# k stacks of the first seven batches loaded through ScalarE's queue, and ScalarE's copies moved within a step

**Trace summary.** One profiled execution on the slowest core, in us unless ns is written; L12 is line 12 of the kernel. 1 busy time (PEld: TensorE's weight loads), 2 busy tenths in 40 slices (PEclk: granted clock), 3 DMA queues, 4 the chain that ended last, 5 costly groups with the idle time before them and its releaser, 6 DMA issues. The chain is left out here.

```text
span 1014.6 us, 22177 instructions
## 1 busy us (share of the span) xinstructions
PE 890.4 (88%) x6666; PEld 720.9 (71%) x6666; DVE 657.9 (65%) x2119; ACT 615.9 (61%) x1414; POOL 404.6 (40%) x405
## 2 busy tenths in 40 slices
PE   7388798898998998999989986468999999999996
PEld 3165476675675666666656764368999999999996
DVE  3297487777867867767777775534665656666553
ACT  2176577677677767767777772224655555555553
POOL 4043222322322412503423025325767657667445
PEclk9699899999999999999999999569999999999999
DMA  5977784766647746846845713965867857755453
GB/s 180 187 136 220 148 160 111 177 145 133 200 99 145 208 99 138 219 103 141 239 77 148 190 58 102 290 205 154 212 151 182 208 112 199 180 135 146 94 95 53
DMA packets 97697, 156.68 MB, mean 154 GB/s; under 512 B 12900, under 2 KB 58725, under 8 KB 96734
## 3 DMA queue, kind: packets, MB, share of 16 engines
q1 hardware_dynamic: 79582, 122.03, 48.5%
q0 software_dynamic: 16768, 31.77, 13.7%
q10 hardware_dynamic: 1280, 2.10, 1.5%
HBM read 104.23 MB, written 64.43 MB: 166 GB/s over the span
## 5 line engine op out<-in xcount | busy, mean ns | idle before, releaser
L822 ACT ACTIVATE probs<-s_bank,neg_max 128x512 f32<-128x512 f32 (+3 forms) x512 | 257.4, 543 | 102.0 <-DVE neg_max L1136 96.6
L1136 DVE CUSTOM_DVE_ANT_0 s_bank<-s_bank,bias_w 128x512 f32<-128x512 f32 (+3 forms) x512 | 240.7, 510 | 28.2 <-PE s_bank L639 27.5
L660 PE MATMUL t_bank<-ident,probs 128*128 128x128 f32 x1280 | 209.4, 278 | 17.8 <-DVE probs_t L1145 10.2
L639 PE MATMUL s_bank<-k_st,q_st 128*128 128x512 f32 (+3 forms) x512 | 173.7, 382 | 37.2 <-DMA k_st<-qk_d 19.3
L660 PEld LDWEIGHTS t_bank<-ident,probs 128*128 128x128 f32 x1280 | 145.3, 142 | 53.0 <-DVE probs_t L1145 19.9
L1434 PE MATMUL s_bank<-x_hi,w_hi 128*128 128x256 f32 x560 | 158.7, 283 | 1.5 <-DVE x_lo L1546 1.5
L1434 PE MATMUL s_bank<-x_lo,w_hi 128*128 128x256 f32 x560 | 159.2, 284 | 0.0
L1434 PE MATMUL s_bank<-x_hi,w_lo 128*128 128x256 f32 x560 | 158.7, 283 | 0.0
L831 ACT COPY probs_t<-t_bank 128x512 f32<-128x512 f32 (+1 forms) x256 | 124.7, 487 | 49.0 <-PE t_bank L660 48.8
L639 PEld LDWEIGHTS s_bank<-k_st,q_st 128*128 128x128 f32 x512 | 88.6, 193 | 81.8 <-issue 42.2
L1601 POOL DMA_INDIRECT out_x<-y_sb,goal x70 | 110.3, 1575 | 39.1 <-issue 19.8
(11 more groups left out here) (208 smaller groups left out, 1624.5 us busy)
## 6 DMA issues: line engine op xcount, KB each, us to landing
q_st<-qk_d SPq DMA_DIRECT2D x128, 128.0 KB
k_st<-qk_d SPq DMA_DIRECT2D x112, 128.0 KB, 4.5
rows_d<-pad_d SPq DMA_DIRECT2D x24, 521.0 KB, 6.3
raw<-in_w_all SPq DMA_DIRECT2D x48, 256.0 KB, 3.2
tile_m<-rows_d SPq DMA_DIRECT2D x35, 265.0 KB, 3.3
tile_x<-rows_d SPq DMA_DIRECT2D x36, 256.0 KB, 3.3
qk_d<-part_hi SPq DMA_DIRECT2D x32, 256.0 KB, 6.1
qk_d<-part_lo SPq DMA_DIRECT2D x32, 256.0 KB, 6.3
```

Source lines behind the costliest of these rows:

```text
L639: mm = pe.matmul(s_bank[n % 4][:, col:col + w], q_st[m][:, hl, j * P:(j + 1) * P], k_st[m][:, hl // 2, 0:w], start=True, stop=True)
L660: mm = pe.transpose(t_bank[n % 2][:, col:col + P], probs[h % 4][:, src:src + P], k.ident[:])
L822: nc.scalar.activation(probs[i % 4][:, P_AT[j]:P_AT[j] + w], s_bank[(3 * i + slot) % 4][:, col:col + w], ACT.Exp, bias=neg_max[:, i % 4, j ...
L1136: v.tensor_tensor_reduce(s, s, k.bias_w[:, i, T - w:T], -1.0, BIG, ALU.add, ALU.min, neg_max[:, i % 4, j:j + 1]).then_inc(biased, 1)
```

**Old kernel.**

| | before |
|---|---|
| median of 3 runs (lowest to highest) | 1014.32 us (1006.84 to 1016.55) |
| profiled execution, its span | 1016.66 us, 1014.6 us |
| PE busy | 890.4 us (88%) |
| DVE, ACT, POOL busy | 657.9, 615.9, 404.6 us |
| k_st loads from SyncE: number, median from issue to landing | 112, 4.5 us |
| k_st loads from ScalarE: number, median from issue to landing | 16, 9.3 us |
| qk_d stores (high, low part), median from issue to landing | 6.1, 6.3 us |

**Reference program.**

```python
h = _layernorm(x, axis=-1) * (1 + ca) + sa
qkv = h @ W_attn + b_attn
q, k, v = jnp.split(qkv, 3, axis=-1)          # each to (B, H, T, D)
att = jnp.einsum('bhtd,bhsd->bhts', q, k) * (1.0 / math.sqrt(D))
att = jnp.where(causal, att + rel_bias, -jnp.inf)
y = jnp.einsum('bhts,bhsd->bhtd', jax.nn.softmax(att, axis=-1), v)
x = x + ga * (y @ W_proj + b_proj)
x = x + gb * ffn(_layernorm(x) * (1 + cb) + sb)   # the experts, a later stage
```

**Modification.** Three things. The k stacks of the next batch, which ScalarE already issued in the first batch, are issued by ScalarE in the six loop batches too, two at the end of each of steps 11 to 14; SyncE keeps q, q1 and k1. The k and k1 stacks are loaded in the order 4 to 7, 0 to 3, so partitions 64 to 127 come first; q keeps its order. In each step ScalarE's copy of the finished sums and its reads of short aux tasks stand before the exponentials of slot 1 instead of behind them.

```diff
+    STACK_ORDER = ((0, 1, 2, 3, 4, 5, 6, 7), (4, 5, 6, 7, 0, 1, 2, 3))
     def load_stack(eng, kind, b, name, j):
...
-        if j == 0:
+        if j == STACK_ORDER[i][0]:
             eng.wait_ge(stored[i], 32 * nth_part(kind, b, name))
...
                     if name in ("q1", "k1", "q", "k"):
                         store_parts(kind, b, name)
-                        if kind != "first" or name in ("q1", "k1"):
-                            for j in range(8):
+                        if name == "q" and kind != "first" or name in ("q1", "k1"):
+                            for j in STACK_ORDER[0 if name[0] == "q" else 1]:
                                 load_stack(sp, kind, b, name, j)
-                        elif name == "k":
-                            for j in range(8):
+                        elif name == "k" and kind == "first":
+                            for j in STACK_ORDER[0]:
                                 load_stack(sp, kind, b, "q", j)
...
                 if kind != "end":
                     exps(kind, b, i, (0,))
+                if part and part[2] == len(PV_PARTS) - 1:
+                    copy_sums(kind, b, i, *part[:2])
                 if turned:
                     copy_transposed(kind, *turned, 1)
+                for name in reads_of(kind, i, 0):
+                    task(kind, b, name)
                 if kind == "first" and i in (2, 4):
                     copy_bias(3 + i, flip_late)
                 if kind != "end":
                     exps(kind, b, i, (1,))
-                if part and part[2] == len(PV_PARTS) - 1:
-                    copy_sums(kind, b, i, *part[:2])
-                for name in reads_of(kind, i, 0):
-                    task(kind, b, name)
...
-                if kind == "first" and 11 <= i < 15:
-                    for j in range(2 * (i - 11), 2 * (i - 10)):
+                if kind in ("first", "loop") and 11 <= i < 15:
+                    for j in STACK_ORDER[1][2 * (i - 11):2 * (i - 10)]:
                         load_stack(act, kind, b, "k", j)
```

More of the change, by code:

```diff
@@ L863, in _ @@
             copy_bias(f, flip_act)
-        for j in range(8):
+        for j in STACK_ORDER[1]:
             load_stack(act, "pro", 0, "k", j)
```

**Effect.** Slower: a run takes 2.6% more time than it did.

The changed kernel takes 1037.84 us (median of 4 runs, 1033.7 to 1046.43) against 1012.87 us before: ratio 1.0261, 95% interval 1.0213 to 1.031. It is slower by 25.0 us. The profiled execution has a span of 1034.3 us, before 1014.6 us.

What follows compares the result with a forecast made beforehand. The prediction took TensorE to bound the attention stage, with the path through the next batch's k stacks. From 1014 us, 42 for late loads less 5 for moved copies gave about 1051 us, range 1028 to 1074.

Steps and rivals of the forecast that it cites:

- ScalarE stalls about 3.3 us a batch behind the store: End of step 11, fourth loop batch: ScalarE waits from about 316.1 to 319.4 us for the k store, 3.3 us.
- the loss falls at the batch's boundary, where the stacks land 7 us too late, 42 us in six batches: Next batch's k stacks: last issue at 331 to 332 us, landing about 336, 7 us late; six loop batches cost 42.
- 23 had been forecast: Fourth loop batch: SyncE stores k at 312.97 us, last k load lands at about 336 us.
- a wait of 6.6 us as the model: First batch already loads through ScalarE: last load issued at 104.53 us, TensorE waited 6.6 us near that boundary.
- the forecast 7: Loop batch boundary: the last k load lands 7 us after TensorE wants it.
- the moved copies give back 5 us: ScalarE's copies ahead of slot 1 cut waits such as 5.7 us for y_un; net of later exponentials, 5 us.
- The sum, 42 lost and 5 won: Whole kernel: 1014 + 42 for late k stacks - 5 for moved copies, about 1051 us.

Runs made afterwards that it cites:

- the three faster runs: Kernel before with only the loop batches' k loads moved to ScalarE, two each at the ends of steps 11 to 14: 1046.27 us over four runs, ratio 1.0308.

**Why the direction was right and its place was not.**

**Main cause.** The change lost 25.0 us mainly because ScalarE, which makes the exponentials, was given a DMA wait in its instruction stream. Ahead of its first k load, in step 11 of each of six loop batches, it has to wait for the store of k, which landed 4.1 us later in the batch that was read (322.81 to 326.93 us); with the two issues behind the wait ScalarE stood idle for 5.04 us there, and for 26.8 us in the six batches. The next exponential had its row maximum at 321.58 us and started at 327.84 us; TensorE, out of free score banks, paused 4.02 us and then ran at half clock for about 5 us. With that wait put alone into the changed kernel with the loop batches' loads of k given back to SyncE, the time rose from 1009.85 to 1031.62 us, 21.8 of the 28.0 us that moving the loads costs (1037.84 - 1009.85). With SyncE storing k ahead of q's loads, so that the wait vanished while the loads stayed on ScalarE, 15.9 of the 28.0 us came back (1021.9 us); with the loads issued four each at the ends of steps 12 and 13, when the store had nearly landed, 14.0 us (1023.8 us). So the standstill is 50 to 78% of the loss, by which way it is put in or taken out; both ways of taking it out bring a cost of their own.

The Trainium skill, "PSUM — Partial Sum Buffer", section "Engine vs sequencer instructions", says that ScalarE's queue is strictly first in, first out. The trace agrees: an exponential whose input was ready stood behind a wait and two issues that had nothing to do with it, while ScalarE was idle for 5.04 us.

**Predicted: ScalarE stalls about 3.3 us a batch behind the store.** Right in kind and a little small: the wait alone took 4.1 us in the batch that was read, and 3.8 us on average (22.6 us in six) where it was put in without loads.

**Predicted: the loss falls at the batch's boundary, where the stacks land 7 us too late, 42 us in six batches.** This step failed in place, and as a sum in size. The lateness itself came: in the batch that was read the stacks were in, and the next batch's first score matmul started, 22.8 us after the store of k was issued, where 23 had been forecast and 15.7 were taken before. But only 1.20 us of this is a wait for the stacks. TensorE had paused for 4.02 us three steps earlier, in step 12, as soon as it had used up its score banks, and had then run at half clock, so it reached the boundary late itself. The batch that was read is also among the worst: over the six batches the first score matmul came 5.5 us later on average (22.6 us against 17.1, counted from SyncE's store of x1 in each batch), and the move of the loads cost 28.0 us, 4.7 a batch, instead of 42.

**Predicted from the first batch: a wait of 6.6 us as the model.** The wait is there, but it is no model of the loop. The loads that ScalarE issues in the first batch take 9.1 us to land in the kernel before and 9.4 us after (medians), against about 3 us at the end of a loop batch. The end of the wait before, and then the last load's issue and the end of the wait after:

```profile
113.52 0.76 PE L639 MATMUL s_bank<-k_st,q_st 128*128 128x512 f32 x1 [6.60 <-issue]
```

```profile
101.20 0.88 ACTq L419 DMA_DIRECT2D k_st<-qk_d  x1
...
110.77 0.76 PE L641 MATMUL s_bank<-k_st,q_st 128*128 128x512 f32 x1 [7.33 <-issue]
```

TensorE went on 9.0 us after the last issue before (104.53 to 113.52 us) and 9.6 us after. That fits the landing of these loads, though the profile doesn't show the releaser. So 6.6 us beside the forecast 7 was chance: the loop's loads land three times as fast, and they were late because they were issued late.

**Predicted: the moved copies give back 5 us.** With k's loads given back to SyncE, copies and orders of partitions together gave 3.0 us with an interval that includes nothing (ratio 0.9977, 0.9944 to 1.001); with ScalarE's loads they gave about 5 us (1043.05, the median of the three faster runs, to 1037.84), with runs that overlap. So the 5 us are neither shown nor refuted. The waits that they were to remove, 5.7 us each for y_un and y_t, did go nearly to zero, but in the profiled run with SyncE's loads 6.8 us of half clock stood against that. The orders of partitions were never tried without the copies.

**Not predicted: the clock.** After the pause TensorE ran at 0.50 for about 5 us, and in all 14.2 us were given up to it in the change from batch 1 to the end of attention, 12.6 of them while TensorE worked, 0.4 us before; with SyncE's loads it was 6.8 us. So a pause costs more than its length. The Trainium skill, "TensorE: Matmul & The Clock Gate", section "What's actually happening", says that the clock depends on how busy TensorE has been of late. The trace agrees where TensorE stands still, 1.00 before and 0.50 after the pause of 4.02 us. The sum, 42 lost and 5 won, was 12 us too pessimistic, although a term that costs was left out of it. That it came as near as that is in part luck: what it named, the wait for the stacks, was 1.1 to 1.2 us a batch, and the pause in step 12 and the half clock, which it did not name, made up most of the rest.

**Open.** Without the standstill 12 to 14 us of loss remain (1021.9 or 1023.8 against 1009.85 us). With the store of k ahead of q's loads, TensorE waited 8.4 us longer for stacks, and ScalarE's loads took 6.9 us to land (median), against 3.3 in the change; with four loads each at the ends of steps 12 and 13 it waited 10.0 us longer for ScalarE, where four issues, 1.74 us in a row, stood ahead of an exponential that was ready. In both the half clock took about 10 us more than with SyncE's loads. These are what the single profiles show, and they overlap; why the clock fell in batches without a long pause was not settled.

**What to carry to other kernels.**

Before a DMA issue moves to an engine that computes, look at the wait in front of it: it stops all that stands behind it, and the engine that feeds on this one pauses about a step later, not where the data is needed. A transfer that depends on a store just made belongs on an engine with nothing else to do: that took back all of the loss here, while issuing behind the store's landing took back half (14.0 of 28.0 us). In a tightly coupled pipeline price a pause of TensorE with the half-clock stretch after it, and expect that small gains can be lost in such stretches.

**What the runs showed of the hardware that was not expected.**

- Half clock also comes without a standstill of several microseconds. With SyncE loading k, the granted clock was 0.50 from about 308 to 311 us, though no wait of TensorE in the 12 us ahead of it was over 0.73 us. That batch ran at a mean clock of 0.95 and took 74.56 us, the next at 1.00 took 70.21 us; a second half-clock stretch in it, from 352 us, came with a wait of 2.02 us for GpSimd's xin, which the next batch did not have.
- ScalarE issues DMAs ahead of the work that stands before them in its program. In the change the two loads at the end of step 12 went out at 328.30 and 328.64 us, while the exponential before them ran only at 329.87 us. The issues themselves took 0.31 to 0.45 us each and left ScalarE's busy time as it was (615.9 us before, 614.3 after). They still hold back what stands behind them: with four issues in a row, 397.37 to 399.11 us, the next exponential, ready at 397.74 us, started at 399.23 us.
